# One layer with a hyperbolic attention block, routed experts and a quantised MLP: f1 factor per half, TensorE work ahead of the routing transposes, five units' gate and up products ahead of the routing weights

## The chip, the cores and the metric

The kernel runs on one core of one Trainium2 chip. The metric is device time in microseconds; the kernel before took 362.03 us in the median of three runs (360.4 to 362.41).

## The reference

`x` has 4 x 256 tokens of width 128; all is float32. A first layer adds `ffn(cond(x))` to `x`, a second layer adds a quantised MLP of an adaptively modulated `x`. The change touches the end of `cond` and the beginning of `ffn` of the first layer:

```python
ff = plin(plin(xm, w_f1, b_f1), w_f2, b_f2)       # plin(x, w, b) = expmap0(logmap0(x) @ w + b)
ff_t = g_mlp * logmap0(ff)
return mobius_add(residual, expmap0(ff_t))
...
scores = sigmoid(x @ gate_w.T); sc = scores + gate_bias   # 64 experts in 8 groups
# the 4 best groups by their two best experts; of these the 8 best experts
tw = scores of those 8 / their sum * 2.5
y = sum over experts e of cw[:, e] * ((silu(x @ Wg[e]) * (x @ Wu[e])) @ Wd[e])
return y + shared expert
```

All 64 experts are computed for all tokens; `cw` is zero for an expert that a token didn't choose.

## The kernel before, in words

Every engine has a program of its own, written out in order, and semaphores tie them together. An engine runs strictly in its order, so what stands behind a waiting instruction waits too.

The 1024 tokens are 8 tiles of 128 rows (`NT`), in two halves of 4 tiles (`HT`, 512 tokens). *f1 and f2* are folded: TensorE makes the f2 products of each tile (L655, three tiles to a PSUM bank), VectorE turns each into a row of `ar` (L1548), makes the f1 norm factor for all 8 tiles in one chain of small steps (L1550 to L1552, `clamp_factor`), applies it tile by tile (L1555) and multiplies each half with its gate (`gated_rows`, L1469, semaphore `wv_ready`). ScalarE squares and sums these rows (L938, L945), and `gyro` (L1484 to L1527) adds them to the residual, giving `hmoe`. ScalarE helps it with `angles` (L951, Tanh) and `scaled` (L957).

*Routing.* TensorE transposes `hmoe` (`transposed`, L465), ScalarE copies the result to `hT` (L847) and makes the high half of the split `hTs` (L1000), VectorE its low half (L1564). TensorE makes the logits (L679), ScalarE their sigmoid (L1003), and VectorE a chain from L1589 to L1641: bias, group maxima, masks (L1623), the 8 best (L1630, L1633), and the weights `cw` in `tmp`. TensorE turns them into rows (`mixing`, L733): for pairs 0 and 1 of experts as rows spread over the partitions (`ringc`), and for all experts as `cwT`. ScalarE copies each from PSUM (`mixing_copy`, L1023, semaphore `cwT_ready`). When four copies are done, SP stores `cwT` to DRAM (L340, L341) and reads rows back as `ringc` for the later pairs.

*Experts.* The unit of work is a pair of experts for one half of the tokens, 64 units r in all (pair r // 2, half `par` = r % 2). Its steps:

- `gate_up`: three float32r matmuls for gate and three for up on TensorE (`three_pass`, L696), into PSUM banks `par` and 2 + `par`
- `silu` on ScalarE (L1008), `product` with up on VectorE (L1570), `mixed` with the routing weights on VectorE (L1652)
- `high` on ScalarE (L1015) and `low_part` on VectorE (L1646): the two parts of the split result
- `down` on TensorE: three matmuls, added up in PSUM bank 4 + `par`

TensorE runs gate and up 3 units ahead of down (`LAG`). The first two units keep their product in SBUF (`tb`, `hb`, by `mixed_home`), all others in place in PSUM bank 6 + `par`. Weights have four slots: SP loads a pair into `ringw` (L279, L281, semaphore `w_loaded`), ScalarE makes the high part in `wsplit` (`split_high`, L1038; the first ones at L992), GpSimd the low part (`split_low`, L413, semaphore `w_split`). Pairs 0 to 3 are loaded early. Pair 4 and later ones stand in SP's program behind the stores of `cwT` and the reads of pairs 2 and 3 (L339 to L352): SP waits, issues, waits:

```python
sp.wait_ge(sem("cwT_ready"), 4)
# store cwT in two parts, wait for the first
for j in range(SPREAD, RING): pair_mix(sp, j, 2 * j)
sp.wait_ge(sem("cw_stored"), 16)
with sp.Fori(0, PAIRS // RING - 1) as it:
    for j in range(RING):
        sp.wait_ge(sem("w_split"), RING * it + j + 1)
        pair_weights(sp, j, 2 * (RING * (it + 1) + j))
        sp.wait_ge(sem("h_done"), 2 * (RING * it + j + 1))
        pair_mix(sp, j, 2 * (RING * (it + 1) + j))
```

`keep_clock` and the loop at L750 are matmuls whose result nobody reads. After the experts come the second layer's modulation and the quantised MLP, which the change doesn't touch.

## Time and profile before

| what | before |
|---|---|
| median of three runs, us | 362.03 (360.4 to 362.41) |
| profiled execution, us | 362.59 |
| its span, us | 360.5 |
| TensorE (PE) busy, us | 309.3 (86%) |
| VectorE (DVE) busy, us | 284.7 (79%) |
| ScalarE (ACT) busy, us | 196.6 (55%) |
| GpSimd (POOL) busy, us | 63.0 (17%) |
| mean granted clock of TensorE | 0.872 |

The profile is of one execution. Times in rows are microseconds from the start of the span; a row's second number is its length (first start to last end where several instructions are merged, `x8`). In brackets stands the idle time of the engine ahead of the row and what ended it. PE is TensorE's matmuls, PEld its weight loads, SPq the transfers that SP issues. A matmul in plain float32 stands as two records, one in float32r as one. PEclk is the granted clock: 1.00 is 2.4 GHz, 0.50 is 1.2 GHz. L12 is line 12 of the kernel before. `pexp` in a row is also `ar`, `wv`, `x1` and `tmp`; `qkT` is also the split `hsplit`; `BIG` is also `ringw` and `ringc`; `SQ` is also `sil`, `tb` and `hb`.

### The profile page before, as it was taken

How to read it: one execution, taken by the hardware profiler on the slowest of the kernel's cores; microseconds unless marked ns; L12 is line 12 of the kernel's file. 1: busy time of each engine (PE TensorE's matmuls, PEld its weight loads, DVE VectorE, ACT ScalarE, POOL GpSimd, SP SyncE). 2: the span in 40 equal slices, each digit the busy share in tenths (PEclk: the TensorE clock that was granted, in tenths of full speed). 3: DMA queues.
4: the chain of work that ended last, by engine and by line, in shares of the span. 5: the costliest groups of instructions: out<-in, count | busy, mean ns of one | idle time of the engine just before them, and what ended most of it. 6: DMA issues, size and time to landing. Idle time of an engine off the chain costs nothing.

```text
span 360.5 us, 5653 instructions
## 1 busy us (share of the span) xinstructions
PE 309.3 (86%) x1598; PEld 224.2 (62%) x1598; DVE 284.7 (79%) x769; ACT 196.6 (55%) x363; POOL 63.0 (17%) x65
## 2 busy tenths in 40 slices
PE   4888789999699781698999999999999998992655
PEld 3655546654499481544777888888888886530335
DVE  4989944567799759588689999998998998668991
ACT  2322666877454116751656576666666665359720
POOL 6000529300000000200022223222232240000200
PEclk9976558999995565589999999999999999997678
DMA  5700000000900000000499977777787620000001
GB/s 141 183 11 2 0 0 2 3 0 3 302 20 3 0 0 2 0 2 0 125 212 215 202 190 186 161 170 185 171 179 175 160 60 1 0 0 0 1 2 58
DMA packets 34468, 28.17 MB, mean 78 GB/s; under 512 B 20931, under 2 KB 30159, under 8 KB 34320
## 3 DMA queue, kind: packets, MB, share of 16 engines
q1 hardware_dynamic: 34448, 27.93, 32.7%
q8 instruction: 10, 0.16, 0.2%
q14 instruction: 10, 0.08, 0.1%
HBM read 27.13 MB, written 0.79 MB: 77 GB/s over the span
## 4 chain that ended last, share of the span: by engine, by line
PE 57%; DVE 24%; issue 9%; ACT 7%; DMA 1%; POOL 1%; DVEq 0%; POOLq 0%; ACTq 0%
PE PS L696 33%; PE PS L533 4%; PE PS L505 3%; PE PS L520 2%; PE PS L835 2%; DVE pmax L1684 2%; PE PS L486 2%; PE PS L818 2%; ACT pexp L927 1%; ACT SQ L945 1%; DMA xt<-in_x_dram 1%; DVE BIG L1352 1%; PE PS L822 1%; DVE qkv L1741 1%; PE PS L679 1%
## 5 line engine op out<-in xcount | busy, mean ns | idle before, releaser
L696 PE MATMUL PS<-hTs,wsplit 128*128 128x512 f32 x384 | 99.8, 395 | 0.2
L696 PEld LDWEIGHTS PS<-hTs,wsplit 128*128 128x128 f32 x384 | 71.5, 188 | 19.5 <-POOL wsplit L413 1.6
L413 POOL TENSOR_TENSOR wsplit<-BIG,wsplit 128x384 fp32r<-128x384 f32 x32 | 32.6, 1021 | 160.9 <-ACT wsplit L1038 114.8
L1008 ACT ACTIVATE SQ<-PS 128x512 f32<-128x512 f32 (+1 forms) x66 | 39.5, 599 | 35.0 <-PE PS L696 32.6
L696 PE MATMUL PS<-qkT,wsplit 128*128 128x512 f32 x192 | 55.3, 397 | 1.1 <-DVE qkT L1646 1.0
L1570 DVE TENSOR_TENSOR PS<-SQ,PS 128x512 f32<-128x512 f32 x62 | 43.0, 693 | 10.7 <-PE PS L696 5.5
L1015 ACT ACTIVATE qkT<-PS 128x512 fp32r<-128x512 f32 x62 | 37.1, 599 | 15.3 <-DVE PS L1652 15.0
L1646 DVE TENSOR_TENSOR qkT<-PS,qkT 128x512 fp32r<-128x512 f32 x62 | 42.6, 686 | 2.5 <-ACT qkT L1015 0.8
L1652 DVE TENSOR_TENSOR PS<-PS,BIG 128x512 f32<-128x512 f32 x62 | 42.8, 690 | 0.0
L696 PEld LDWEIGHTS PS<-qkT,wsplit 128*128 128x128 f32 x192 | 35.9, 188 | 10.1 <-DVE qkT L1646 1.9
L927 ACT ACTIVATE pexp<-PS 128x1024 f32<-128x1024 f32 x32 | 31.0, 1022 | 10.4 <-PE PS L520 10.3
L1361 DVE CAST qkT<-PS 128x512 fp32r<-128x512 f32 x16 | 11.1, 692 | 12.3 <-PE PS L505 12.2
L465 PE MATMUL PS<-ident,u 128*128 128x128 f32 x32 | 7.7, 396 | 13.5 <-DVE u L1527 9.9
L533 PE MATMUL PS<-pexp,BIG 128*32 128x256 f32 x256 | 18.2, 405 | 0.1
L1038 ACT ACTIVATE wsplit<-BIG 128x384 fp32r<-128x384 f32 x30 | 15.5, 517 | 1.4 <-DMA BIG<-in_L_ffn_We_down_dram 1.4
L634 PEld LDWEIGHTS PS<-hcT,BIG 128*128 128x128 f32 x64 | 15.3, 335 | 0.0
L634 PE MATMUL PS<-hcT,BIG 128*128 128x4 f32 x64 | 15.3, 377 | 0.0
L505 PE MATMUL PS<-ident,BIG 128*128 128x128 f32 x64 | 13.4, 350 | 2.1 <-DVE BIG L1352 2.1
L465 PEld LDWEIGHTS PS<-ident,u 128*128 128x128 f32 x32 | 5.1, 198 | 16.0 <-DVE u L1527 10.5
L520 PEld LDWEIGHTS PS<-qkT 32*128 32x128 f32 x128 | 8.2, 206 | 9.4 <-issue 4.1
L520 PE MATMUL PS<-qkT 32*128 32x256 f32 x128 | 12.6, 359 | 1.5 <-DVE qkT L1361 0.9
L801 PE MATMUL PS<-ident,gmx 128*128 128x128 f32 x5 | 1.7, 343 | 12.2 <-DVE gmx L1699 12.2
(342 smaller groups left out, 491.8 us busy)
## 6 DMA issues: line engine op xcount, KB each, us to landing
BIG<-cw_dram SPq DMA_DIRECT2D x60, 256.0 KB, 4.0
BIG<-in_L_cond_W_dram SPq DMA_DIRECT2D x1, 2048.0 KB, 8.8
BIG<-in_L_ffn_We_gate_dram SPq DMA_DIRECT2D x32, 64.0 KB, 3.4
BIG<-in_L_ffn_We_up_dram SPq DMA_DIRECT2D x32, 64.0 KB, 3.1
BIG<-in_L_ffn_We_down_dram SPq DMA_DIRECT2D x32, 64.0 KB, 2.9
xt<-in_x_dram SPq DMA_DIRECT2D x1, 512.0 KB, 4.0
out_dram<-pexp SPq DMA_DIRECT2D x2, 256.0 KB, 2.4
w_ada<-in_L_cond_w_ada_dram SPq DMA_DIRECT2D x1, 384.0 KB, 4.0
```

Of the source, the lines that this page charges most:

```text
L413: G.tensor_tensor(wsplit[:, j, :, 1, :], ringw[:, j, :, :], wsplit[:, j, :, 0, :].bitcast(F32), ALU.subtract).then_inc(sem("w_split"), 1)
L505: m = T.transpose(PS[:, qkT_bank(n), g * P:(g + 1) * P], src[:, t, 4 * g:4 * g + 4, :, :].rearrange("p h c d -> p (h c d)"), ident[:, :])
L520: m = T.matmul(PS[:, 2 * (n % 2) + j, kt * S:(kt + 1) * S], qkT[r0:r0 + 32, b % 2, 1, g, kt * P:(kt + 1) * P], qkT[r0:r0 + 32, b % 2, 0, g ...
L533: m = T.matmul(PS[32 * j:32 * j + 32, 5 + grp % 2, 0:S], vs[:, b * TB + kt, 4 * g + j, :], pexp[:, (2 * grp + j // 2) % 4, (2 * (j % 2) + ...
L634: m = T.matmul(PS[:, 3, :].rearrange("p (k b r) -> p k b r", k=4, b=B)[:, k, :, r], w2v[:, k, :, r], hcT[:, :], start=True, stop=True)
L696: m = T.matmul(dst, w[:, cw_, 0:n], x[:, cx, :], start=(start and i == 0), stop=(stop and i == 2), skip_group_check=skip)
L927: A.activation(pexp[:, n % 4, :], PS[:, 2 * (n % 2):2 * (n % 2) + 2, :].rearrange("p a n -> p (a n)"), ACT.Exp, scale=1.0 / math.sqrt(HD)) ...
L1008: A.activation(sil[0:m, par, :], PS[0:m, par, :], ACT.Silu).then_inc(sem("silu_done"), 1)
L1015: A.activation(hsplit[:, slot, 0, :], mixed_home(par, first), ACT.Copy).then_inc(sem("hi_done"), 1)
L1570: V.tensor_tensor(dst, sil[0:m, par, :], PS[0:m, 2 + par, :], ALU.mult).then_inc(sem(done), 1)
L1646: V.tensor_tensor(hsplit[:, slot, 1, :], mixed_home(par, first), hsplit[:, slot, 0, :].bitcast(F32), ALU.subtract).then_inc(sem("lo_done"), 1)
L1652: V.tensor_tensor(mixed_home(par, first), tb[:, par, :] if first else PS[:, 6 + par, :], ringc[:, j, par * HALF:(par + 1) * HALF], ALU.mul ...
```

## The change

The f2 products lie two tiles to a PSUM bank, each with its own count of `f2_mm`; the f1 factor is made for each half (`f1_factor`), and rows of other tiles stand between its links. TensorE gets six unread matmuls (`keep_clock(3, 6)`) behind the last gated product and ahead of the transposes of `hmoe`. ScalarE loads Sigmoid's table where it loaded Tanh's, makes the high parts of the weights of all four slots in the time of `gyro` (before: two of them, behind `scaled`), and makes each half of `hTs` right behind its copy. Gate and up of units 0 to 4 (before: 0 to 2) stand ahead of the routing weights on TensorE, with three of the four unread matmuls taken out, and products 1 and 2 among VectorE's routing steps. The results of the first six units lie in SBUF (`unit_home`: `ar`, `wv`, `x1`). The first eight units are written out in a new order on each engine. SP's and GpSimd's programs are unchanged. The core of the diff:

```diff
...
+    EARLY = 5
+    HOMES = 6
...
+        def unit_home(r, par):
+            if isinstance(r, int) and r < HOMES:
+                return pexp[:, r // 2, par * HALF:(par + 1) * HALF]
+            return PS[:, 6 + par, :]
...
+            pe.wait_ge(sem("wv_ready"), 4)
+            keep_clock(3, 6)
             for n in range(2):
                 transposed(hmoe, "sum1_ready", n, "hT_mm", 4)
...
+            for r in range(2, EARLY):
+                first_gate_up(r)
...
-            for _ in range(4):
-                T.matmul(PS[:, 7, :], ident[:, :], w_f1[:, :], start=True, stop=True)
+            T.matmul(PS[:, 7, :], ident[:, :], w_f1[:, :], start=True, stop=True)
             mixing(0, (0, 1))
             mixing(1, None)
-            for k in range(STEP):
-                if (k + LAG) % 2 == 0:
-                    pe.wait_ge(sem("w_split"), (k + LAG) // 2 + 1)
-                gate_up(k + LAG + 2, (k + LAG) % 2, (k + LAG) // 2 % WS)
-                down(k + 2, k % 4, k % 2, k // 2 % WS)
-                if k == 0:
-                    mixing(2, (2, 3))
+            first_gate_up(5)
+            first_down(0)
+            mixing(2, (2, 3))
+            first_down(1)
+            first_gate_up(6)
+            first_down(2)
+            first_down(3)
+            for r in range(4, STEP):
+                first_gate_up(r + LAG)
+                first_down(r)
...
-            A.activation(table_scratch[:, :], magic_neg[:, :], ACT.Tanh)
+            A.activation(table_scratch[:, :], magic_neg[:, :], ACT.Sigmoid)
...
+            first_high(0)
+            angles(1)
+            for j in range(1, RING):
+                first_high(j)
+            scaled(1)
             for n in range(2):
                 copy_out(hT[:, n * HALF:(n + 1) * HALF], n, "hT_mm", n + 1, "hT_ready")
-            for n in range(2):
                 act.wait_ge(sem("hT_ready"), n + 1)
...
-            expert_units(0, first=True)
+            for r in range(EARLY):
+                silu_routed(r, r % 2)
+            for n in range(2):
+                mixing_copy(n, 1 + n, ringc[:, 0, :], P)
+            for r in range(2):
+                first_high_part(r)
+            for n in range(2):
+                mixing_copy(n, 3 + n, cwT, NE)
+            silu_routed(5, 1)
+            for n in range(2):
+                mixing_copy(n, 5 + n, ringc[:, 1, :], P)
+            first_high_part(2)
+            first_high_part(3)
+            silu_routed(6, 0)
+            split_high(2, 0, 2)
+            first_high_part(4)
+            silu_routed(7, 1)
+            first_high_part(5)
+            split_high(3, 1, 2)
+            first_high_part(6)
...
+            def f1_factor(n, between):
+                h = half(n)
...
+                def link(i, ins):
+                    go(ins)
+                    made = steps[0]
+                    between(i)
+                    dve.wait_ge(sem("dve_step"), made)
...
+            f1_linear(0)
+            for t in range(2):
+                f2_row(t)
+            f1_linear(2)
             settle()
+            f1_factor(0, rows_meanwhile)
+            f1_linear(4)
+            f1_linear(6)
+            f2_row(7)
             dve.wait_ge(sem("ld_f2"), 48)
+            settle()
+            f1_factor(1, clamped_meanwhile)
+            for t in range(HT, NT):
+                f2_clamped(t)
+            gated_rows(1, 1)
             gyro(1, x1, hmoe)
...
-            product_routed(0, 0, first=True, wait_slot=False)
+            product_routed(0, 0, wait_slot=False)
...
+            product_routed(1, 1, wait_slot=False)
             settle()
             for t in range(NT):
                 go(V.match_replace(rest[:, t, :], m8[:, t, :], cand[:, t, :], 2 * BIG))
+            product_routed(2, 0, wait_slot=False)
...
+            product_routed(3, 1, wait_slot=False)
+            first_mixed(0)
+            first_mixed(1)
+            first_low(0)
+            first_low(1)
+            product_routed(4, 0, wait_slot=False)
+            product_routed(5, 1, wait_slot=False)
+            first_mixed(2)
+            first_mixed(3)
+            first_low(2)
+            first_low(3)
+            first_mixed(4)
+            product_routed(6, 0, wait_slot=False)
+            first_low(4)
+            first_mixed(5)
+            product_routed(7, 1, wait_slot=False)
+            first_low(5)
+            first_mixed(6)
+            first_low(6)
+            first_mixed(7)
...
```

By `rows_meanwhile` and `clamped_meanwhile`, which `between` calls, one row of f2 stands in links 0, 1, 4, 6 and 8 of the first half's chain, and a clamped row of the first half in links 0 to 3 of the second's, with `gated_rows(1, 0)` in link 6. Unit r's `silu_routed`, `first_high_part`, `first_mixed` and `first_low` are the steps named above for one unit; `split_high(2, 0, 2)` is the high part of pair 4's weights, which waits for their transfer, and `split_high(3, 1, 2)` that of pair 5's.

## Rows read from the trace of the kernel before

**Rows 1.** the chain that ended last, late part: start us, us, what

```profile
162.60 16.99 issue
179.71 4.71 issue
184.47 1.03 POOL wsplit L413
185.54 115.84 PE PS L696 x498
```

**Rows 2.** timeline at unit 8: start, us, engine, line, operation [idle before, releaser]

```profile
182.46 0.60 ACT L1015 ACTIVATE qkT<-PS 128x512 fp32r<-128x512 f32 x1 [0.88 <-DVE PS L1652]
...
183.86 0.53 ACT L1038 ACTIVATE wsplit<-BIG 128x384 fp32r<-128x384 f32 x1 [0.79 <-DMA BIG<-in_L_ffn_We_down_dram]
...
185.54 1.22 PEld L696 LDWEIGHTS PS<-hTs,wsplit 128*128 128x128 f32 x6 [0.58 <-POOL wsplit L413]
...
188.15 0.53 ACT L1038 ACTIVATE wsplit<-BIG 128x384 fp32r<-128x384 f32 x1 [0.61 <-DMA BIG<-in_L_ffn_We_down_dram]
```

**Rows 3.** timeline from the routing weights to the transfers

```profile
172.54 1.06 ACT L1023 ACTIVATE gates<-PS 64x512 f32<-64x512 f32 x2
...
174.84 1.97 PE L745 MATMUL PS<-ident,pexp 128*64 128x128 f32 x32
...
178.38 0.43 SPq L279 DMA_DIRECT2D BIG<-in_L_ffn_We_gate_dram  x1
```

**Rows 4.** timeline from the new rows to the logits

```profile
146.12 2.19 DVE L1527 SCALAR_TENSOR_TENSOR u<-pexp,st 128x128 f32<-128x128 f32 x8
...
147.31 2.17 PE L465 MATMUL PS<-ident,u 128*128 128x128 f32 x8 [9.88 <-DVE u L1527]
...
148.95 1.16 ACT L847 ACTIVATE uT<-PS 128x512 f32<-128x512 f32 x2
...
151.16 1.28 ACT L1003 ACT_TABLE_LOAD   x1
...
153.29 0.60 ACT L1003 ACTIVATE qkv<-PS 128x512 f32<-128x512 f32 x1 [0.85 <-PE PS L679]
```

**Rows 5.** timeline of VectorE and GpSimd in the routing

```profile
153.93 0.69 DVE L1589 TENSOR_TENSOR qkv<-qkv,gate_b 128x512 f32<-128x512 f32 x1 [1.97 <-ACT qkv L1003]
...
161.56 1.04 POOL L413 TENSOR_TENSOR wsplit<-BIG,wsplit 128x384 fp32r<-128x384 f32 x1 [11.22 <-ACT wsplit L1038]
161.78 1.37 DVE L1623 TENSOR_TENSOR qkv<-qkv 128x512 f32<-128x512 f32 x1
...
168.71 0.69 DVE L1641 TENSOR_TENSOR pexp<-qkv,st 128x512 f32<-128x512 f32 x1
```

**Rows 6.** busy time by stretch: length; PE, PEld, DVE, ACT, POOL; granted PEclk; DMA; GB/s

```profile
122.15:127.15 5.00, 5.00 (x21) 3.18 (x21) 3.04 (x5) 0.52 (x1) 0.00 (x0) 0.71 0.00 0
147.30:155.50 8.20, 8.08 (x27) 5.67 (x28) 3.81 (x10) 7.31 (x12) 1.96 (x2) 0.50 0.00 0
326.10:331.10 5.00, 0.32 (x1) 0.13 (x1) 4.27 (x7) 4.90 (x6) 0.00 (x0) 0.88 0.00 0
...
344.60:349.60 5.00, 0.97 (x5) 0.76 (x5) 4.62 (x13) 1.62 (x2) 0.00 (x0) 0.73 0.00 0
349.00:355.00 6.00, 6.00 (x33) 6.00 (x34) 2.11 (x5) 1.35 (x2) 0.00 (x0) 0.60 0.01 3
```

**Rows 7.** timeline: dense matmuls at 122, the f1 factor and gated rows on VectorE

```profile
122.15 3.40 PE L645 MATMUL PS<-uT,GF 128*128 128x512 f32 x4 [0.17 <-ACT uT L871]
...
131.07 0.86 DVE L1548 SCALAR_TENSOR_TENSOR pexp<-PS,st,GF 128x128 f32<-128x128 f32 x3
...
133.78 0.17 DVE L1550 TENSOR_TENSOR st<-st 128x8 f32<-128x8 f32 x1
...
138.62 0.69 DVE L1469 TENSOR_TENSOR pexp<-pexp,gates 128x512 f32<-128x512 f32 x1
...
141.27 0.17 DVE L1155 TENSOR_SCALAR st<-st 128x16 int32<-128x16 int32 x1 [0.19 <-ACT SQ L945]
```

More of the change, by code:

```diff
@@ L987, in _, with first_high @@
                 gated_sums(1, n)
-            angles(1)
-            scaled(1)
-            for j in range(AHEAD):
+            def first_high(j):
                 act.wait_ge(sem(f"w_loaded{j}"), 48)
@@ L1008, in silu, with high @@
                 A.activation(sil[0:m, par, :], PS[0:m, par, :], ACT.Silu).then_inc(sem("silu_done"), 1)
-            def high(r, par, slot, wait_slot=True, first=False):
+            def high(r, par, slot, wait_slot=True):
                 act.wait_ge(sem("h_done"), r + 1)
@@ L1042, in expert_units @@
                 for k in range(STEP):
                     j = k // 2
-                    if first and k == 2:
-                        silu_routed(2, 0)
-                        for n in range(2):
-                            mixing_copy(n, 1 + n, ringc[:, 0, :], P)
-                        high(0, 0, 0, wait_slot=False, first=True)
-                        for n in range(2):
-                            mixing_copy(n, 3 + n, cwT, NE)
-                        high(1, 1, 1, wait_slot=False, first=True)
-                        for n in range(2):
-                            mixing_copy(n, 5 + n, ringc[:, 1, :], P)
-                    else:
-                        silu_routed(STEP * it + k, k % 2)
@@ L1056, in expert_units @@
-                    if not (first and k < 3):
-                        high(STEP * it + k - 1, (k - 1) % 2, (k - 1) % 4, wait_slot=not (first and k < 5))
-                    if k % 2 == 1 and not (last and j >= RING - AHEAD):
-                        split_high(RING * it + j, (j + AHEAD) % RING, it + 1 + (j + AHEAD) // RING,
-                                   wait_slot=not (first and j < 2))
-            expert_units(0, first=True)
+                    silu_routed(STEP * it + k, k % 2)
+                    high(STEP * it + k - 1, (k - 1) % 2, (k - 1) % 4)
```

121 lines of the change are left out of this document (69 added, 52 removed).

## The prediction

> **What bounds the kernel now.** I read the chain of waits first. From 185.54 us on it is one piece of TensorE matmuls of the experts (498 in 115.84 us, 0.2326 us each, so 9 x 0.2326 = 2.09 us for a unit of gate, up and down), and what starts this piece is a low split of expert weights on GpSimd, after long stretches in which the chain has nothing but "issue" [rows 1]. The reader is to see two things: once the stream of units runs, TensorE paces it to the end, and the stream begins when weights are there, not when TensorE is free. So any gain upstream counts only as far as it moves unit 8's start (185.54).
>
> Next the timeline around that start [rows 2]. ScalarE idles 0.79 us for the transfer of pair 4's weights, which lands at 183.85; split high 0.53, split low 1.03, and TensorE, which had waited 0.58, starts unit 8. Pair 5 shows the same wait at 188.15. Pair 4's transfer is issued at 178.38, and SP, which issues strictly in order, comes to it only behind the stores of the routing weights, which wait for the two `cwT` copies that end at 172.54 + 1.06 = 173.60 [rows 3]. From 173.60 to 185.54 everything hangs on transfers: 183.85 - 173.60 = 10.25 us from the copies to the landing. That chain the change doesn't shorten.
>
> Then the routing stretch [rows 4, 5]: the sigmoid of the logits at 153.29, VectorE's chain from 153.93 to the weights at 168.71 + 0.69 = 169.40, without idle time of note. The clock is last: TensorE's granted clock is 0.50 (1.2 GHz) from 147.3 to 155.5 us, so transposes and logits run at half rate [rows 6].
>
> **The change, step by step.** I follow one number: when the `cwT` copies end, then when unit 8 starts.
>
> 1. *f1 factor per half.* Now eight rows of f2 take 0.29 us each (0.86 for three), the factor is a chain of some ten small steps from 133.78, and the last gated product is done at 138.62 + 0.69 = 139.31; gyro's root starts at 141.27, released by ScalarE [rows 7]. After it there are two chains of ten steps at about 0.2 us, of which some nine hide a row. VectorE gets a second chain (about 2.0 us), hides about nine rows in links (about 0.13 us saved each, 1.2 us) and starts on two tiles instead of three (some 0.4 us earlier). The last gated product comes out 0.3 us later, the first some 0.3 earlier, so ScalarE's sums end earlier while VectorE's own row products end later. Bounds -0.3 to +0.4; I take 0.
>
> 2. *Six matmuls ahead of the transposes.* They wait for the last gated product (139.3), when TensorE is idle, and hold up only the transposes queued behind them, due 8 us later. One of 512 columns takes 3.40 / 2 = 1.70 us at 1.2 GHz (two records each) [rows 7]. How soon does the clock rise? A stretch's mean clock tells when the level changed in it: 0.71 over the 5 us from 122.15, where dense matmuls begin, is 2.9 us at 0.50 and 2.1 at 1.00; 0.60 over the 6 us from 349.0 is 4.8 at 0.50 [rows 6]. So it rises at 142.2 to 144.1, and the six end at 139.3 + 10.2 - (10.2 - 2.9)/2 = 145.9, or at 146.8 by 4.8, before the first rows of `hmoe` release the transposes at 147.31 [rows 4]. ScalarE has the weight splits and the effective-weight copies behind it by then (they cost nothing: it idles while VectorE does gyro's small steps), so its copy of `hT` no longer starts late (148.95 now, 0.6 after the first transposes). With half the row time for transposes and logits: rows ready 148.31, transposes +0.55, copy +0.6, high half and queue +0.3, four logits matmuls +1.0, arrival 0.2: sigmoid at 151.0 instead of 153.29, -2.2. If the clock doesn't rise it is -0.5 (only ScalarE's order). The sigmoid's table is loaded early, so its 1.28 us load (now hidden ahead of 153.29) is out of the way.
>
> 3. *VectorE's chain to the weights.* It gets two products, 2 x 0.62 (0.69 less the overlap of back-to-back ones) = +1.24. The masking step L1623 takes 1.37 us beside a GpSimd split at 161.56, while another step of 128x512 takes 0.69 [rows 5]; now no split is there, -0.68. But the four early splits (4 x 1.0 us from 148.3) lie beside the two low halves of `hTs` and L1589, three operations of this kind: 0 to +2.0; I take +0.5, as only one of them is on the path for all its length. Sum -2.2 + 1.24 - 0.68 + 0.5 = -1.1: weights at 168.3.
>
> The Trainium skill says why these rows can differ: in "GPSIMD Engine Reference", section Specifications, GpSimd shares its SBUF interfaces with VectorE and contends with operations that have two SBUF inputs. The doubled row agrees. By that rule units 2 to 5, whose mixed products now live in SBUF, pay where their low half meets a split (step 5), a cost that PSUM homes did not have: step 5 at +1.0 by the rule, at +0.5 without it.
>
> 4. *From the weights to the copies.* Now 173.60 - 169.40 = 4.20. ScalarE's new order puts `high` of unit 1 ahead of the two `cwT` copies, and it waits for unit 1's mixed product: +0.6 to +0.8. So the copies end at 168.3 + 4.9 = 173.2, -0.4. No transfer is added or moved in SP's program, and the early splits of pairs 2 and 3 free nothing that SP waits for there. So pair 4 is issued at 178.0 and lands at 183.45.
>
> 5. *Unit 8.* ScalarE's new order puts pair 4's split *ahead of* `high` of unit 4; before, that `high` ran at 182.46, ahead of the wait [rows 2]. ScalarE has nothing to do from about 178, sits on the transfer, and `high` 4, `low` 4 and `down` 4 are queued behind it; TensorE's queue holds `down` 4 ahead of gate 8. So: 183.45 + 0.53 + 0.60 + 0.69 [rows 5] + 0.70 (three matmuls) and 0.1 of hand-overs = 186.1, +0.5 against 185.54. If `low` 4 is slowed by the GpSimd split beside it (183.95 to 185.0), +1.0. With all hand-overs at their least, +0.2. Pair 5's split stands ahead of `high` 6 in the same way and adds nothing beyond that.
>
> 6. *TensorE meanwhile.* The units made ahead are real work saved, and they become idle time. From 168.3: the first mixing 1.97 like the third [rows 3], eight transposes 1.1 (half of 2.17 in [rows 4]), gate and up of 5, 6 and 7 (1.40 each), `down` 0 to 3 (0.70 each), the third mixing 1.97: 168.3 + 3.1 + 4.2 + 2.8 + 2.0 = 180.4. `down` 4 can start at 185.4. TensorE idles 5.0 us in one piece, where now it idles 0.58. Read in the same way, the clock fell 2.3 us after the dense matmuls that end at 344.6 (0.73 over 5 us) and 3.8 us after those that end at 326.1 (0.88) [rows 6]. Five is beyond both, so it falls inside the gap. The stream restarts at 1.2 GHz and stays there 2.9 to 4.8 us: half of that is lost, 1.45 to 2.4; I take 1.9. At full rate TensorE would have no slack there (`down` 6 would follow gate 9 within 0.1 us), so the loss counts in full, and nothing later gives it back: VectorE needs three operations of 0.62, about 1.9 of a unit's 2.09 us.
>
> Sum: 0.5 + 1.9 = +2.4 us against the profiled execution's 362.59 (span 360.5 and 2.1 around it), 365.0. That execution lies 0.56 over the median of the runs, 362.03 (360.4 to 362.41), so the forecast in medians is 364.4.
>
> **Rivals.**
>
> *No fall of the clock.* The gap is the same but closes early or the clock lasts. Then +0.2 to +1.0, in medians 362.2 to 363.0. For it: the rows show only two falls. Against: both came earlier than 5 us.
>
> *The units ahead are won.* Pair 4's weights land some 3 us earlier, so that neither the split nor `high` 4 waits. TensorE would then run on from 180.4 with `down` 4 (VectorE and ScalarE hand over at about 181.6), unit 8 at 182.4, -3.1 and by the medians 358.9. It decides from the point at which the weights land before 180.5, three us sooner than SP's order gives them; half of the gain is 360.5. Against: the two waits for transfers in [rows 2], and the unchanged order of SP.
>
> *The clock doesn't rise ahead of the routing* (the far side of step 2). Then step 2 gives -0.5, the copies end at 173.60 - 0.5 + 1.24 - 0.68 + 0.5 + 0.7 = 174.9, lands at 185.15 and unit 8 starts at 187.8, and with the clock's fall +4.2: 366.2. It decides from the point at which the sigmoid starts after 152.
>
> *The sigmoid's table lacks Tanh.* Then a load of 1.28 us [rows 4] stands on the path ahead of the angles at 143.2 and a second one ahead of the sigmoid: +1.3 upstream, and by the same chain 365.7. No row shows Tanh and Sigmoid on one table. "ScalarE: Activation LUTs", section Table sets, of the Trainium skill lists Tanh in the sigmoid set, by which this rival would be out; no run here shows it yet.
>
> **How the numbers follow.** Forecast case (gap and fall): 0.56, spread 363.6 to 365.6. No fall: 0.21. Units won: 0.12. Clock not risen or tables: 0.11. About 0.5% (1.8 us) is what can be told from no change, so slower begins at 363.8 and faster ends at 360.2. Slower: 0.48 of the first and 0.10 of the last; faster: 0.10 of "units won"; the rest same. Range 361.0 to 366.6: the lower end takes in the cheap half of the second rival, the upper the third. The likeliest case's own range stands above.
>
> **What would show it.** Right: the sigmoid near 151; the weights near 168.3; SP's issue of pair 4 near 178.0; an idle stretch of TensorE of 4 to 5 us ahead of `down` 4 (released by VectorE, and behind it ScalarE waiting for We_down); a granted clock of 0.50 from some point in it to about 189; L696's chain of the same matmul count but a longer span. Wrong: pair 4's split without a wait for a transfer, unit 8 earlier than 185, or a clock of 1.00 throughout the gap.

## The result, and the profile after

The changed kernel is slower: 367.83 us in the median of four runs (366.33 to 371.64) against 362.07 (360.4 to 362.41), ratio 1.0184, 95% interval 1.0098 to 1.0271. Two later series of the same kernel gave 1.0149 (1.0123 to 1.0175) and 1.0171 (1.0126 to 1.0216): +5.8, +5.5 and +5.3 us by the medians. Forecast was +2.4 us, 364.4, with 361.0 to 366.6 as its range. The sign and the place were right, the size was not.

| what | before | after |
|---|---|---|
| profiled execution, us | 362.59 | 366.33 |
| its span, us | 360.5 | 364.3 |
| TensorE busy, us | 309.3 | 310.8 |
| VectorE busy, us | 284.7 | 286.9 |
| ScalarE busy, us | 196.6 | 196.3 |
| mean granted clock | 0.872 | 0.892 |

The mean clock is higher and the time longer: the clock rose where little hung on it and fell where much did.

The timeline of after from the unread matmuls to the copies of `cwT` answers to [rows 3 to 5]:

```profile
138.97 7.16 PE L615 MATMUL PS<-w_f,ident 128*128 128x512 f32 x12 [3.55 <-DVE pexp L1497]
...
147.95 5.26 POOL L417 TENSOR_TENSOR wsplit<-BIG,wsplit 128x384 fp32r<-128x384 f32 x4 [46.33 <-DVE u L1555]
...
148.42 2.05 PE L684 MATMUL PS<-gate_wT,uT 128*128 128x64 f32 x16
...
150.51 0.60 ACT L1022 ACTIVATE qkv<-PS 128x512 f32<-128x512 f32 x1 [0.53 <-PE PS L684]
...
151.13 1.22 DVE L1672 TENSOR_TENSOR qkv<-qkv,gate_b 128x512 f32<-128x512 f32 x1 [0.18 <-ACT qkv L1022]
152.39 1.10 DVE L1679 TENSOR_TENSOR qkv<-qkv 128x256 f32<-128x256 f32 x1
...
167.39 0.69 DVE L1726 TENSOR_TENSOR pexp<-qkv,st 128x512 f32<-128x512 f32 x1
...
172.05 1.05 ACT L1042 ACTIVATE gates<-PS 64x512 f32<-64x512 f32 x2
```

The logits run at full clock (2.05 us for 3.68), the sigmoid starts at 150.51 for 153.29, and the weights are there at 168.08 for 169.40. But two steps of VectorE's chain lie beside GpSimd's four splits and take 1.22 and 1.10 us, and the copies end at 173.10 for 173.60, which is no gain, since this execution began its f2 products 0.52 us earlier (table below).

The same timeline at the gap answers to [rows 2]:

```profile
175.07 3.29 SPq L292 DMA_DIRECT2D BIG<-cw_dram  x4
178.78 0.43 SPq L283 DMA_DIRECT2D BIG<-in_L_ffn_We_gate_dram  x1
...
183.89 0.52 ACT L1056 ACTIVATE wsplit<-BIG 128x384 fp32r<-128x384 f32 x1 [5.90 <-DMA BIG<-in_L_ffn_We_down_dram]
184.32 0.61 ACT L1034 ACTIVATE qkT<-pexp 128x512 fp32r<-128x512 f32 x1
...
184.97 1.07 DVE L1731 TENSOR_TENSOR qkT<-pexp,qkT 128x512 fp32r<-128x512 f32 x1 [3.18 <-ACT qkT L1034]
...
186.09 1.65 PE L701 MATMUL PS<-qkT,wsplit 128*128 128x512 f32 x3 [5.46 <-DVE qkT L1731]
...
187.54 2.76 PE L701 MATMUL PS<-hTs,wsplit 128*128 128x512 f32 x6
190.10 0.94 PE L701 MATMUL PS<-qkT,wsplit 128*128 128x512 f32 x3
190.88 1.54 PE L701 MATMUL PS<-hTs,wsplit 128*128 128x512 f32 x6
```

ScalarE waits 5.90 us for pair 4, `high` 4, `low` 4 and `down` 4 follow in a row, TensorE idles 5.46 us and starts again at half rate: 1.65 and 2.76 us, where the same groups take 0.86 and 1.55 at full clock. The busy time by stretch (columns as in [rows 6]) shows the clock of it, of before and then of after:

```profile
180.00:186.00 6.00, 5.85 (x26) 4.44 (x25) 5.25 (x9) 3.71 (x8) 1.68 (x2) 1.00 1.13 214
186.00:192.00 6.00, 6.00 (x27) 4.68 (x26) 5.38 (x10) 3.32 (x7) 1.01 (x1) 1.00 1.09 208
```

```profile
168.00:180.00 12.00, 11.63 (x100) 9.31 (x101) 7.33 (x12) 6.62 (x12) 0.00 (x0) 1.00 0.35 90
180.00:186.00 6.00, 0.64 (x3) 0.19 (x1) 2.33 (x4) 1.53 (x3) 0.99 (x1) 0.79 1.11 217
186.00:195.00 9.00, 8.91 (x30) 7.19 (x31) 7.95 (x14) 5.33 (x10) 2.02 (x2) 0.76 1.05 218
```

To compare executions a zero is needed that the change doesn't touch: ahead of the first f2 product they differ by up to 1.3 us (it starts at 128.2 to 129.5). Each entry below is a row's start less that start; "unit 31" is the 34th Silu on ScalarE.

| profiled execution | its us | sigmoid | mixing | split of pair 4 | unit 31 |
|---|---|---|---|---|---|
| before | 362.59 | 24.04 | 40.21 | 54.61 | 105.38 |
| before, again (x_before) | 362.41 | 24.04 | 40.36 | 54.68 | 105.54 |
| after | 366.33 | 21.78 | 39.41 | 55.16 | 108.94 |
| after, x_again | 366.09 | 22.14 | 39.72 | 55.59 | 108.81 |
| after, x_third | 366.28 | 21.51 | 39.15 | 54.51 | 108.69 |
| x_noclock | 367.37 | 23.72 | 40.16 | 55.69 | 110.08 |
| x_fill | 368.39 | 21.98 | 39.73 | 56.21 | 110.55 |
| x_order | 365.93 | 21.54 | 39.19 | 55.32 | 108.18 |
| x_warm | 364.57 | 22.13 | 39.72 | 55.40 | 107.29 |
| x_split | 365.98 | 21.76 | 38.99 | 54.71 | 108.70 |
| x_early | 362.57 | 22.14 | 39.72 | 49.46 | 104.06 |
| x_early_deep | 364.44 | 21.87 | 42.65 | 52.42 | 107.14 |
| x_early_fill | 361.03 | 22.09 | 39.70 | 49.45 | 103.55 |
| b_clock | 361.50 | 22.37 | 38.68 | 53.02 | 103.70 |
| b_clock_early | 360.30 | 22.36 | 38.68 | 52.19 | 103.29 |

In the three profiles of after, a sigmoid 2.2 us earlier on average is a mixing 0.9 us earlier, a split of pair 4 that is 0.4 later, and a unit 31 that is 3.4 later. From the split to unit 31 it is 50.8 and 50.9 us in the two profiles of before and 53.2 to 54.2 in the three of after.

### The profile page after: what moved, and what is told of

Same layout as the page of the kernel before. It is cut to its first block, busy times and chain, and to the rows that moved or that the text cites. A ratio compares the mean times of both kernels' runs of the same rounds, so it can differ in the third digit from the quotient of the medians.

```text
span 364.3 us, 5682 instructions
## 1 busy us (share of the span) xinstructions
PE 310.8 (85%) x1604; PEld 223.9 (61%) x1604; DVE 286.9 (79%) x780; ACT 196.3 (54%) x362; POOL 64.2 (18%) x65
## 4 chain that ended last, share of the span: by engine, by line
PE 58%; DVE 29%; ACT 5%; issue 4%; DMA 3%; SPq 1%; DVEq 0%; ACTq 0%
PE PS L701 33%; PE PS L537 4%; PE PS L490 3%; PE PS L509 3%; PE PS L524 2%; PE PS L849 2%; DVE pmax L1790 2%; PE PS L832 1%; ACT pexp L941 1%; DMA BIG<-in_L_ffn_We_down_dram 1%; PE PS L469 1%; DVE BIG L1380 1%; DMA xt<-in_x_dram 1%; PE PS L649 1%; PE PS L836 1%
## 5 line engine op out<-in xcount | busy, mean ns | idle before, releaser
L701 PEld LDWEIGHTS PS<-hTs,wsplit 128*128 128x128 f32 x384 | 72.6, 190 | 21.8 <-DVE st L1658 3.1
L417 POOL TENSOR_TENSOR wsplit<-BIG,wsplit 128x384 fp32r<-128x384 f32 x32 | 33.8, 1061 | 163.4 <-ACT wsplit L1056 117.0
L1653 DVE TENSOR_TENSOR PS<-SQ,PS 128x512 f32<-128x512 f32 x58 | 40.3, 695 | 10.2 <-PE PS L701 9.4
L1731 DVE TENSOR_TENSOR qkT<-PS,qkT 128x512 fp32r<-128x512 f32 x58 | 39.7, 684 | 1.7 <-ACT qkT L1034 1.3
L1737 DVE TENSOR_TENSOR PS<-PS,BIG 128x512 f32<-128x512 f32 x58 | 40.0, 690 | 0.0
L1034 ACT ACTIVATE qkT<-PS 128x512 fp32r<-128x512 f32 x58 | 34.7, 599 | 4.1 <-DVE PS L1737 3.8
L1056 ACT ACTIVATE wsplit<-BIG 128x384 fp32r<-128x384 f32 x28 | 14.5, 517 | 6.1 <-DMA BIG<-in_L_ffn_We_down_dram 6.1
L615 PE MATMUL PS<-w_f,ident 128*128 128x512 f32 x16 | 9.0, 716 | 3.5 <-DVE pexp L1497 3.5
L490 PE MATMUL PS<-w_qkv,uT 128*128 128x384 f32 x16 | 10.5, 822 | 1.7 <-DVE qkv L1340 1.5
```

Source lines behind the costliest of these rows:

```text
L417: G.tensor_tensor(wsplit[:, j, :, 1, :], ringw[:, j, :, :], wsplit[:, j, :, 0, :].bitcast(F32), ALU.subtract).then_inc(sem("w_split"), 1)
L701: m = T.matmul(dst, w[:, cw_, 0:n], x[:, cx, :], start=(start and i == 0), stop=(stop and i == 2), skip_group_check=skip)
L1034: A.activation(hsplit[:, slot, 0, :], unit_home(r, par), ACT.Copy).then_inc(sem("hi_done"), 1)
L1653: V.tensor_tensor(dst, sil[0:m, par, :], PS[0:m, 2 + par, :], ALU.mult).then_inc(sem(done), 1)
L1731: V.tensor_tensor(hsplit[:, slot, 1, :], unit_home(r, par), hsplit[:, slot, 0, :].bitcast(F32), ALU.subtract).then_inc(sem("lo_done"), 1)
L1737: V.tensor_tensor(unit_home(r, par), unit_home(r, par), ringc[:, j, par * HALF:(par + 1) * HALF], ALU.mult).then_inc(sem("h_done"), 1)
```

## The experiments

Theory A: the gap ahead of `down` 4 and the clock that falls in it make the loss. Medians are of each kernel's own runs, ratios to the kernel before run beside it.

**The changed kernel again, twice (x_again, x_third).**

> The changed kernel as it is, once more, for its spread. The first profiled execution of it explains +3.8 us against the execution of before (364.3 against 360.5), the median of the runs +5.8. Theory A, the gap alone: the runs agree with the profiled execution, ratio about 1.010 (365.7 us), and the higher runs were chance. Theory B, a second loss that comes and goes: the runs spread again from 366 to 372, the mean granted clock is lower in the longer ones, and a profile of one shows a second stretch at half clock that the first profile did not have.

> The changed kernel as it is, a third time, for more runs and one more profile. Two profiled executions of it, both among its quickest (366.09 and 366.33), put unit 11 at 67.1 to 67.2 us after the first f2 product (before: 64.5 to 64.6). Theory D (the longer executions lose in the gap: pair 4 lands later there and the clock stays low longer, as in the 368.39 of the kernel with the filled idle stretch, 68.8): a profile over 367 shows unit 11 at 68 or later and the mixing at 39.4 to 39.8. Theory C (they lose inside the routing): such a profile shows the mixing at 41 or later. A profile of a quick execution tells neither.

Measured: 366.89 (366.09 to 368.01) and 366.60 (366.0 to 368.94). x_again meets neither theory: its ratio, 1.0149, is above A's 1.010, its runs spread less than B's, and its longest run has the granted clock of its quickest (0.888 and 0.887). All three profiled executions of the changed kernel happen to be among the quickest of their series (0.3 to 1.5 us under the medians) and show +3.2 to +3.6 us at unit 31, while the two of before are long ones: 362.59 lies 0.5 us over its median, 362.41 lies 1.0 over the 361.41 of the runs beside it. So the profiles differ by 3.7 us, the medians by 5.3 to 5.8. x_third's profile (366.28) is of a quick one and so decides nothing between the two theories.

**ScalarE's order (x_order).**

```diff
-            split_high(2, 0, 2)
             first_high_part(4)
+            split_high(2, 0, 2)
...
-            split_high(3, 1, 2)
             first_high_part(6)
+            split_high(3, 1, 2)
```

> The changed kernel with the split of pair 4 behind high 4 and the split of pair 5 behind high 6 in ScalarE's order. Theory A (the block in ScalarE's order and the clock that falls in the gap): high 4 starts when mixed 4 ends, 181.2, low 4 ends near 181.9, the down of unit 4 starts at 182.0 in place of 186.1, then unit 8's gate still waits for pair 4 (split 183.9, GpSimd 184.5 to 185.5) and starts near 185.7 in place of 187.5; no single idle stretch of TensorE over 3.5 us, so its clock stays up, and unit 11's gate comes near 192.3 in place of 195.0: -2.7 us, about 365 us by the median. Rival (the gap is set by the transfer of pair 4 alone, the order inside it does not matter): unit 8 starts within 0.5 us of 187.5, the time does not move.

Measured: 366.05 (364.12 to 367.77), ratio 1.012 (1.0087 to 1.0153): 0.84 us under the changed kernel run beside it, whose runs overlap with these, where 2.7 was expected. TensorE's timeline of x_order:

```profile
181.55 0.96 PE L701 MATMUL PS<-qkT,wsplit 128*128 128x512 f32 x3 [1.23 <-DVE qkT L1731]
185.59 2.93 PE L701 MATMUL PS<-hTs,wsplit 128*128 128x512 f32 x6 [3.08 <-POOL wsplit L417]
188.32 1.48 PE L701 MATMUL PS<-qkT,wsplit 128*128 128x512 f32 x3
189.60 1.95 PE L701 MATMUL PS<-hTs,wsplit 128*128 128x512 f32 x6
```

`down` 4 is 4 us earlier, as expected, and unit 8 starts when the split lets it. But the wait only moved: there are two idle stretches of 1.23 and 3.08 us, and the clock, which was expected to stay up, falls all the same. Its mean of 0.60 over 183 to 186 puts the fall at about 183.6; after has it at about 183.5 (0.79 over 180 to 186).

**The gap filled (x_warm, twice).**

```diff
             for r in range(4, STEP):
                 first_gate_up(r + LAG)
+                if r == 4:
+                    pe.wait_ge(sem("silu_done"), 9)
+                    keep_clock(0, 6)
                 first_down(r)
```

> The changed kernel with six products that nobody reads on TensorE between the gate and up of unit 7 and the down of unit 4 (0.85 us each at full clock, 5.1 us in all, in a gap of 5.46 us). Theory A: the gap stays (the down of unit 4 still starts near 186.1) but the clock does not fall: the down takes 0.86 in place of 1.65 and unit 8's gate and up 1.55 in place of 2.76, unit 11's gate comes near 193.3 in place of 195.0, -1.5 to -2.0 us. Rival (no loss by the clock, only by the wait): unchanged within 0.3 us.

> The changed kernel with the six unread products in the gap, again: its first six runs stood close together (363.7 to 364.6). Theory D (the spread of the changed kernel is made behind the gap, by the clock): they stay within 363.5 to 365.5, median 363.9. Theory C (a clock that falls inside the routing makes it, in a third to a half of the executions): some of the new runs at 367 or more.

Measured: 363.87 (363.68 to 364.61) and 364.88 (363.38 to 365.81): 3.0 and 1.7 us under the changed kernel run beside it. TensorE's timeline of x_warm:

```profile
180.28 5.31 PE L615 MATMUL PS<-w_f,ident 128*128 128x512 f32 x12
185.82 0.95 PE L701 MATMUL PS<-qkT,wsplit 128*128 128x512 f32 x3 [0.23 <-DVE qkT L1734]
186.61 1.55 PE L701 MATMUL PS<-hTs,wsplit 128*128 128x512 f32 x6
```

`down` 4 starts where it started, and the units behind it run at full rate. In profiles this is 1.5 us at unit 31 (107.29 and 107.27 against 108.7 to 108.9); counted from the split of pair 4, which comes at 55.4 in both, it is 1.3 to 2.3 us (51.89 to unit 31 against 53.2 to 54.2). By the medians the clock in the gap costs 1.7 to 3.0. None of the twelve runs reaches 366, where the changed kernel begins. But the second series spreads over 2.4 us, 363.38 to 365.81, a little beyond the 363.5 to 365.5 expected and with a median 1 us above the expected one: part of the spread has another source than the clock in this gap.

**Pair 4 earlier (x_early).**

```diff
+            for j in range(RING):
+                sp.wait_ge(sem("w_split"), j + 1)
+                pair_weights(sp, j, 2 * (RING + j))
             sp.wait_ge(sem("cwT_ready"), 4)
```

(and the later loop without them.)

> The changed kernel with the weights of pairs 4 to 7 asked for on SP's queue right after the splits of pairs 0 to 3, ahead of the wait for the routing weights' copy, in place of behind the reads of the mixing rows. Theory A (pair 4's late weights make the gap): pair 4 lies in SBUF before 165, its split runs near 178, high 4 waits only for mixed 4 (181.2), the down of unit 4 starts near 182.5, unit 8's gate near 183.3 (before: 185.54), the clock stays up: 5 us less than the changed kernel, about 362 to 363 by the median and 1 to 2 us under the kernel before by the profile. Rival (contention or the mixing rows' reads set the pace): unit 8 not before 186, gain under 1.5 us.

Measured: 362.63 (360.05 to 365.03), ratio 1.0023 (0.9992 to 1.0053): 4.3 us regained, a median as expected (362 to 363), though its runs spread over 5 us. The timeline of x_early:

```profile
178.97 0.52 ACT L1063 ACTIVATE wsplit<-BIG 128x384 fp32r<-128x384 f32 x1
...
181.75 0.69 DVE L1744 TENSOR_TENSOR pexp<-pexp,BIG 128x512 f32<-128x512 f32 x1 [2.43 <-DMA BIG<-cw_dram]
...
183.14 0.69 DVE L1738 TENSOR_TENSOR qkT<-pexp,qkT 128x512 fp32r<-128x512 f32 x1
...
183.88 0.96 PE L708 MATMUL PS<-qkT,wsplit 128*128 128x512 f32 x3 [2.18 <-DVE qkT L1738]
```

The split waits for nothing, and the wait for pair 4 is replaced by one for the mixing rows of pair 2, 2.18 us of idle TensorE. `low` 4 takes 0.69 us, since no split lies beside it. By the Trainium skill, "DMA: Bandwidth & Descriptors", section Queues, rings and completion order, each DMA engine consumes the descriptors of one issuer in ring order, though a later one may finish its write first; by that, weights issued behind four reads of 256 KB are taken up behind them. That the wait is gone agrees with it but doesn't show it by itself, since here pair 4 is also issued 29 us earlier (149.84 against 178.78).

**What makes the upper group of the early kernels (x_early_warm, x_early_deep, then x_early_fill, x_early_deep_fill).** "warm" has two unread products ahead of `down` 4; "deep" this order on TensorE, and the like on the others:

```diff
-            for r in range(4, STEP):
+            first_gate_up(7)
+            for r in range(4, STEP - 1):
-                first_gate_up(r + LAG)
+                first_gate_up(r + LAG + 1)
                 first_down(r)
+            first_down(STEP - 1)
```

> The changed kernel with pairs 4 to 7 asked for early, and two unread products (1.7 us) in the 2.18 us that TensorE still stands idle ahead of the down of unit 4. The runs of the kernel without these products fell into two groups, 360.1 to 360.4 and 361.8 to 365.0. Theory B (the second group are executions in which the clock falls after that idle stretch): the upper group is gone, median 360.0 to 360.8, highest under 362. Rival (the spread has another place, the end or the part before the gap): the two groups stay, median 362 to 363.

> The changed kernel with pairs 4 to 7 asked for early, and the gate and up of unit 8 ahead of the down of unit 4 on TensorE (the product of unit 6 ahead of the mixing of unit 4 on VectorE, Silu of unit 7 ahead of high 4 on ScalarE). Theory A (what is left of the gap is the wait for the mixing rows of pair 2, and work that does not need them can fill it): TensorE idles under 1 us there, unit 11's gate comes 1.2 to 1.6 us earlier than without the move, the median 359.5 to 361 and no upper group. Rival (the rows of units 5 to 7 come late in turn, so the gap moves to the down of unit 5): within 0.5 us of the kernel without the move.

Measured: 361.42 (359.67 to 365.05) and 361.33 (360.06 to 364.97). Both upper groups stayed, so the 2.18 us gap ahead of `down` 4 is not their cause. x_early_deep's profile fell into it (364.44). Its timeline has an idle stretch on TensorE and then a wait of VectorE inside the routing chain:

```profile
156.57 1.82 PE L708 MATMUL PS<-hTs,wsplit 128*128 128x512 f32 x6 [1.84 <-DVE st L1667]
```

```profile
164.39 0.21 DVE L1726 MATCH_REPLACE8 qkv<-qkv 128x64 f32<-128x64 f32 x1
166.93 0.69 DVE L1662 TENSOR_TENSOR pexp<-SQ,PS 128x512 f32<-128x512 f32 x1 [2.33 <-PE PS L708]
```

and its busy time by stretch the reason:

```profile
156.00:159.00 3.00, 2.14 (x7) 1.38 (x8) 2.71 (x22) 0.95 (x2) 0.00 (x0) 0.82 0.02 3
159.00:162.00 3.00, 3.00 (x5) 1.33 (x5) 2.90 (x20) 0.25 (x1) 0.00 (x0) 0.50 0.00 0
162.00:165.00 3.00, 3.00 (x6) 1.18 (x5) 2.60 (x21) 0.00 (x0) 0.00 (x0) 0.50 0.00 0
165.00:168.00 3.00, 3.00 (x9) 2.32 (x8) 1.07 (x2) 0.60 (x1) 0.00 (x0) 0.50 0.00 0
```

TensorE idled 1.84 us ahead of the up of unit 0, the clock fell at about 158, gate and up of the units made ahead ran at 1.2 GHz, and VectorE, with product 2 standing among its routing steps, waited for them: the mixing came at 42.65 in place of 39.2 to 39.7. "fill" puts two unread products into that idle stretch:

```diff
                 three_pass(PS[:, par, :], wsplit[:, j, 0, :, :], x, P, True, True).then_inc(sem("gate_mm"), 1)
+                if first:
+                    keep_clock(7, 2)
                 pe.wait_ge(sem("t_done"), q - 1)
```

(`first` for unit 0 alone.)

> Pairs 4 to 7 asked for early and the two unread products between the gate and the up of unit 0, nothing else moved. Early weights alone: 360.1 to 360.4 (4 of 12 runs) and 361.8 to 365.0 (8 of 12). Theory C: no run above 363, median 360.2 to 361.5. Rival (early weights have a slow part of their own, from the transfers or the remaining 2.2 us gap): runs above 363.5 stay.

> Pairs 4 to 7 asked for early, unit 8's gate and up ahead of the down of unit 4, and the two unread products between the gate and the up of unit 0. Without these products the runs fell into two groups, 360.1 to 360.4 (6 of 12) and 362.3 to 365.0. Theory C: one group, median 360.0 to 360.5, highest under 361.5. Rival: the two groups stay.

Measured: 360.41 (359.83 to 361.31) and 361.26 (359.76 to 362.62). Without the filling 14 of 36 runs stood at 363.8 or more, with it none of 24. So the idle stretch inside the routing makes the upper group. The narrow group expected of x_early_deep_fill (360.0 to 360.5, highest under 361.5) did not come: what spreads the runs below 363 is not shown.

**The same filling in the changed kernel (x_fill).**

> The changed kernel with two unread products (1.7 us) on TensorE in the 1.8 us that it idles between the gate and the up of unit 0 (154.9 to 156.8). A profiled execution of a sister kernel that took 364.44 where its quick executions took 360.1 shows TensorE at 1.2 GHz from 158.5 to 168 and VectorE waiting 2.33 us inside the routing chain for the up of unit 2, the weights 3 us late. Theory C (in a part of the executions the clock falls behind that idle stretch, and the units made ahead then hold up the routing): the idle stretch filled, the slow part is gone: runs between 365.7 and 366.5, median 366.1, spread under 1 us. Rival (the fall has nothing to do with the idle stretch): median 366.9 to 367.8, spread 2 to 5 us as in the changed kernel.

Measured: 367.82 (364.99 to 368.91). The expectation failed: the spread stayed. The profile took a long execution, and shows another place. Its timeline:

```profile
185.09 0.52 ACT L1058 ACTIVATE wsplit<-BIG 128x384 fp32r<-128x384 f32 x1 [6.62 <-DMA BIG<-in_L_ffn_We_down_dram]
...
187.28 1.65 PE L701 MATMUL PS<-qkT,wsplit 128*128 128x512 f32 x3 [6.17 <-DVE qkT L1733]
...
188.72 2.76 PE L701 MATMUL PS<-hTs,wsplit 128*128 128x512 f32 x6
...
191.28 1.48 PE L701 MATMUL PS<-qkT,wsplit 128*128 128x512 f32 x3
```

Mixing in time (39.73), pair 4 split at 56.21 in place of 54.5 to 55.6, a gap of 6.17 us, and one more group at half rate (1.48 at 191.28; after has 0.94 there). So this long execution of the changed kernel's order lost its time at the gap: of its 1.61 us over after at unit 31, 1.05 stand already in the later split, the rest comes behind it.

**The gains alone (b_early, b_clock, b_clock_early; x_before beside).** b_clock is the kernel before with two parts of the change:

```diff
+            pe.wait_ge(sem("wv_ready"), 4)
+            keep_clock(3, 6)
             for n in range(2):
                 transposed(hmoe, "sum1_ready", n, "hT_mm", 4)
...
-            A.activation(table_scratch[:, :], magic_neg[:, :], ACT.Tanh)
+            A.activation(table_scratch[:, :], magic_neg[:, :], ACT.Sigmoid)
```

> The kernel before as it is, for a second profile. Its profiled execution took 362.59, the highest but one of 17 runs (360.5 to 362.6). Theory: an execution near 361 shows the same stretches from the f2 products to unit 11 within 0.3 us (62.8), and differs ahead of the f2 products and in the last 50 us by where the clock happens to change; then the measured +5.5 us by the medians is 3.5 to 3.9 us of the routing and the gap and the rest a loss that comes with the phase of the clock. Rival: the stretch from the f2 products to unit 11 itself is 1 us or more shorter in it.

> The kernel before, with the weights of pairs 4 to 6 asked for ahead of the wait for the routing weights' copy. Theory A (pair 4 was the bound of the kernel before too, by its 0.58 us wait for the GpSimd split of pair 4 and ScalarE's 0.79 us for its We_down): unit 8's gate comes 0.5 to 1.0 us earlier, 360.4 to 361.0 by the median. Rival (the transfers were hidden in the kernel before): 361.4 within 0.4.

> The kernel before with two parts of the change alone: six unread products ahead of the routing transposes and the Sigmoid table. Theory C (the change is two things: a sigmoid 2.2 us earlier, which is a gain, and units made ahead, which turn it into a loss): sigmoid 21.8 to 22.1 us after the first f2 product in place of 24.04, mixing 38.0 to 38.3 in place of 40.2 to 40.4, all that follows 2.0 to 2.2 us earlier, median 359.2 to 359.6. Rival (a gain ahead of the routing weights does not reach the end, since the transfers of pair 4 or the clock set the rest): 360.8 to 361.6.

> The kernel before with the six unread products, the Sigmoid table and the weights of pairs 4 to 6 asked for early. Early weights alone moved the kernel before by -0.4 us (0.9983, 0.9964 to 1.0002). Theory C: the two gains add, median 358.7 to 359.3. Rival (the same wait ends both): no quicker than the two parts without early weights.

Measured: x_before 361.82 (360.53 to 362.48), its profile again a long one, so what an execution at 360.5 does differently stays open. b_early 361.01, 0.9983 (0.9964 to 1.0002): no difference that can be told. b_clock 361.45 (360.02 to 363.82), 1.0006 (0.9982 to 1.0031): the profile has 1.7 to 1.8 us at unit 31 (103.70; 2.0 to 2.2 expected), the median, expected at 359.2 to 359.6, has nothing of it, as the rival said; why its runs spread was not found. Both together: 360.09 (359.85 to 360.76), 0.9961 (0.9943 to 0.9979), faster than the kernel before, but by less than the two gains added (358.7 to 359.3 expected). What early weights add is seen in ScalarE's split of pair 4, first in b_clock, then in b_clock_early:

```profile
181.97 0.53 ACT L1040 ACTIVATE wsplit<-BIG 128x384 fp32r<-128x384 f32 x1 [0.73 <-DMA BIG<-in_L_ffn_We_down_dram]
```

```profile
180.44 0.52 ACT L1050 ACTIVATE wsplit<-BIG 128x384 fp32r<-128x384 f32 x1
```

**What the earlier sigmoid is worth in the changed kernel (x_noclock), and what eats it (x_split, x_early_fill_split).** x_noclock leaves out the six unread products ahead of the transposes; x_split holds GpSimd's splits 2 and 3 back:

```diff
             for j in range(RING):
+                if j == 2:
+                    pool.wait_ge(sem("t_done"), 1)
                 split_low(j, j)
```

> The changed kernel without the six unread products ahead of the routing transposes. Theory (they do what the forecast said, and nothing else takes their place): sigmoid 24.0 us after the first f2 product in place of 21.8 to 22.1, and everything behind it 1.5 to 2.2 us later, median 368.5 to 369.5. Rival (the pair's landing or the clock sets the end, so the earlier sigmoid was worth little): within 0.7 us of the changed kernel.

> The changed kernel with GpSimd's splits of pairs 2 and 3 held back until the first shared product is done (156.6), so that they no longer run beside the first steps of the routing chain on VectorE (1.23 and 1.11 us there, 0.69 and 0.43 us in the kernel without the early sigmoid). Theory E (these two steps give back 1.2 us of the 2.2 us of the earlier sigmoid): the two steps at 0.69 to 0.72 and 0.43 to 0.45, the mixing 38.3 to 38.8 us after the first f2 product in place of 39.2 to 39.7, median 365.4 to 366.2. Rival (the splits cost as much wherever they lie): mixing unchanged within 0.3 us.

> Early weights, the filled idle stretch and the splits of pairs 2 and 3 held back: what the runs so far point to within the changed kernel's order. Theory E: 0.7 to 1.2 us quicker than without the held splits (360.41 there), median 359.3 to 359.8, under both kernels. Rival (the mixing rows' reads set the down of unit 4, so the end does not move): 360.2 to 360.7.

Measured: x_noclock 367.44 (365.81 to 368.63) beside 366.60 of the changed kernel: 0.84 us, between the 1.5 to 2.2 expected and the rival's 0.7, and the runs overlap. The sigmoid is 1.6 to 2.2 us later (23.72), the mixing only 0.4 to 1.0 (40.16). Its splits are over when the chain begins, by its timeline:

```profile
147.56 4.75 POOL L417 TENSOR_TENSOR wsplit<-BIG,wsplit 128x384 fp32r<-128x384 f32 x4 [46.27 <-DVE u L1553]
...
152.63 0.69 DVE L1670 TENSOR_TENSOR qkv<-qkv,gate_b 128x512 f32<-128x512 f32 x1 [1.17 <-ACT qkv L1020]
153.36 0.43 DVE L1677 TENSOR_TENSOR qkv<-qkv 128x256 f32<-128x256 f32 x1
```

0.69 and 0.43 us, where after has 1.22 and 1.10: 1.20 us of the earlier sigmoid are given back in two instructions. x_split: 365.62 (364.11 to 369.32). Its timeline:

```profile
151.14 0.69 DVE L1674 TENSOR_TENSOR qkv<-qkv,gate_b 128x512 f32<-128x512 f32 x1 [0.18 <-ACT qkv L1024]
151.86 0.42 DVE L1681 TENSOR_TENSOR qkv<-qkv 128x256 f32<-128x256 f32 x1
...
155.59 2.01 POOL L417 TENSOR_TENSOR wsplit<-BIG,wsplit 128x384 fp32r<-128x384 f32 x2 [5.18 <-DVE st L1660]
155.66 1.07 DVE L1696 TENSOR_TENSOR qkv<-qkv 128x64 f32<-128x64 f32 x1
```

The two steps are back at 0.69 and 0.42, and the step that now lies beside the splits, a small one, takes 1.07 in place of 0.28. The mixing comes at 38.99, outside the 38.3 to 38.8 expected: the contention is shown, its removal is only half a gain, because it goes where the splits go. That the median still fell into the expected range (365.4 to 366.2) is luck, with runs over 5 us and no run of the changed kernel beside them. The Trainium skill's "GPSIMD Engine Reference", section Specifications, names VectorE instructions with two SBUF inputs as those that contend with GpSimd; the slowed steps, and `low` 4 of a unit whose result lies in SBUF (1.07 us beside a split, 0.69 without), agree, and so does the other side: in before, a product with one input in PSUM (185.00) takes 0.70 us beside the split of 184.46 to 185.49.

x_early_fill_split: 359.91 (358.98 to 362.32), 0.9948 (0.9929 to 0.9967). This beats both kernels, as b_clock_early does; which of the two is better the intervals don't tell. What holding the splits back adds is open: the median lies between what theory (359.3 to 359.8) and rival (360.2 to 360.7) expected, x_early_fill was not run beside it, and the mixing is 0.35 us earlier in the profile (39.35 against 39.70).

## Why the prediction missed, step by step

Most of the mechanism was forecast, one stretch of it was not, and the size was too small. Times here are again counted from the first f2 product, where the prediction compared times from the start of the span.

1. *f1 per half: nothing.* Right: gyro's root starts 12.02 us after the first f2 product before ([rows 7] for 141.27) and 12.09 after.
2. *Six matmuls ahead.* Right in its own term: logits at full rate (2.05 us), sigmoid -1.9 to -2.5 us, -2.2 forecast, and no table load between 134.8 and 151.1. The rival of a table without Tanh is out, as "ScalarE: Activation LUTs", section Table sets, of the Trainium skill has it.
3. *VectorE's chain.* Mechanism right, term too small: contention 1.20 us on the path (x_noclock against after), 0.5 taken. The mixing came 0.5 to 1.1 us earlier than in the first profile of before, 0.8 on average, where 1.1 was forecast for the weights: that the miss is only 0.3 is luck, smaller terms fell the other way.
4. *The copies, then the landing of pair 4.* The 0.7 for ScalarE's order was nearly right (from mixing to the copies' end 173.60 - 169.46 = 4.14 before, 173.10 - 168.14 = 4.96 after). **Here the prediction failed**: it put the end of the copies 0.4 us earlier, took the time from there to the landing as fixed, and so put the landing 0.4 earlier; it came 0.4 later. The copies end on average where they ended (44.35 and 44.50 us before; 44.37, 44.67 and 44.11 in the three profiles of after), and from there to the split it is 10.4 to 10.9 us in place of 10.2 and 10.3. Of the 0.84 missed, some 0.4 lies ahead of the copies and some 0.5 in the stretch that was taken as fixed. From the first read of mixing rows to the split of pair 4 it is 8.22 to 8.28 us in three profiles of the order of before (x_before and b_clock among them; in before the read is the row below) and 8.4 to 9.6 in nine of the changed order. Why, is open. SP takes 3.2 to 3.3 us to issue the four reads in six of these nine and 2.39 in all others, but that doesn't explain it: the three with 2.39 took the longest on average (8.59, 9.19, 9.55 against 8.43 to 8.98).

```profile
175.58 2.39 SPq L288 DMA_DIRECT2D BIG<-cw_dram  x4
```

5. *Unit 8.* Order and chain right: 2.20 us from the split to `down` 4, with `low` 4 slowed to 1.07, which the forecast priced as the upper end. With the clock kept up (x_warm, x_warm2) the way from the split to unit 31 is 51.89 us, 1.1 more than in before; 0.5 + 0.4 = 0.9 was forecast for it. The landing on top of it and `down` 4 at half rate make unit 8's weights 2.1 us later in after (187.11 - 128.73 = 58.38 against 185.54 - 129.25 = 56.29), where the forecast had +0.5.
6. *TensorE idle, clock falls.* Right: gap 5.07 to 5.56 us in the quick executions (5.0 forecast), clock down in it (0.79 over 180 to 186, 0.76 behind it, where before has 1.00), so the rival without a fall is out; between profiles it is worth 1.5 us at unit 31 or 1.8 on average counted from the split (1.9 forecast), 1.7 to 3.0 between medians.

So at unit 31 the quick profiles have 0.44 + 1.08 + 1.84 = +3.36 us where the forecast had -0.4 + 0.9 + 1.9 = +2.4: the landing is the term of the sum that was wrong.

The second thing that failed is the last line of the sum: one execution stood for the median. It took the 0.56 us by which the profiled execution of before lay over its median to hold for the changed kernel too. A further 0.6 us lies behind the units, below, which the forecast put at nothing. With it, and with f2 products that begin 0.2 us earlier on average, the profiles differ by 3.7 us. The other 1.6 to 2.0 of the medians is no stretch that a profile shows: 0.5 to 1.0 us of it is that the profiled executions of before are long ones, the rest that those of the changed kernel are quick ones (0.3 to 1.5 under their medians). What its longer executions lose can be read only from two variants of it, x_fill (a gap of 6.17 us, unit 31 at +5.1) and x_noclock (split at 55.69, unit 31 at +4.6): a later landing and more time at half rate, in shares that stay open. Whether the clock also falls inside the routing of the changed kernel, as it does in the kernels with early weights, no profile shows.

The rival "units ahead are won" had its turning point right: with pair 4 there before 180.5 the loss is gone. Its price was too good (358.9; x_early 362.63, x_early_fill 360.41), because the next wait is for the mixing rows and because the units made ahead tie VectorE's chain to TensorE's clock.

## What to carry to other kernels

Work made ahead of a late input does not bring the input earlier: it turns covered waiting into an idle stretch, and what TensorE loses by its clock behind that stretch can exceed what it saved. Ask first what the late transfer stands behind in its queue; in the changed kernel, moving three lines of SP's program gave back 4.3 us, in the kernel before, where the wait for pair 4 was short, nothing that can be told. And don't put a product that needs TensorE among the steps of a chain on which everything waits, unless TensorE has no idle stretch ahead of it.

## What was not expected of the hardware

A VectorE step of 0.28 us took 1.07 beside a GpSimd split, one of 0.43 took 1.10, one of 0.69 took 1.22: in these three the shortest step loses most, and all come out a little over the length of one split (1.0 us). Not each step of a size loses alike: one of 0.69 took 1.37 in before ([rows 5]), and `low` 4 took 1.07.

One wait in the MLP, far from the change and with the same instructions, is 0.36 us longer in all profiles of the changed order and in none of the five of the order before; VectorE's timeline of before and of after there:

```profile
328.07 0.29 DVE L1704 TENSOR_REDUCE gmr<-PS 128x1 f32<-128x128 f32 x1 [0.49 <-PE PS L801]
```

```profile
331.75 0.29 DVE L1810 TENSOR_REDUCE gmr<-PS 128x1 f32<-128x128 f32 x1 [0.85 <-PE PS L815]
```

TensorE's matmul ahead of it takes 0.32 us in both. The cause is open. Another 0.28 us lies between unit 31 and the adapter's first matmul (71.64 before, 71.93 after); b_clock has it too, so it doesn't come from the units made ahead.
